# Weighted sums laid out by the columns of the output projection, and a new order of pieces

**Trace summary.** The page is one execution under the profiler, slowest core; times in us unless marked ns, Lnnn a source line. Parts: engine busy times, 40 slices in busy tenths (PEclk is TensorE's granted clock), DMA queues, the critical chain, the costliest instruction groups (busy, mean ns, idle before and its releaser), DMA issues.

```text
span 2469.4 us, 42691 instructions
## 1 busy us (share of the span) xinstructions
PE 1835.1 (74%) x14047; PEld 1288.5 (52%) x14047; DVE 1622.3 (66%) x3113; ACT 1282.2 (52%) x2982; POOL 1291.5 (52%) x1169
## 2 busy tenths in 40 slices
PE   1277877777777777777777777777777786968490
PEld 0155555555555555555555555555555554746370
DVE  8887677777777777777777777777777642311010
ACT  2256555555555555555555555555555544424130
POOL 4654444444444444444444444444444215788787
PEclk6567677777777777777777777777777766989795
DMA  3011000000000111000000000000000001233233
GB/s 98 19 26 23 17 22 21 21 21 21 21 21 22 22 22 22 22 21 21 21 21 21 21 21 21 21 21 21 21 21 19 20 5 41 45 41 42 47 36 33
DMA packets 211005, 64.69 MB, mean 26 GB/s; under 512 B 147590, under 2 KB 202767, under 8 KB 210960
## 3 DMA queue, kind: packets, MB, share of 16 engines
q1 hardware_dynamic: 188386, 47.31, 8.4%
q0 software_dynamic: 22528, 16.79, 4.9%
q10 hardware_dynamic: 46, 0.00, 0.0%
HBM read 34.70 MB, written 29.36 MB: 26 GB/s over the span
## 4 chain that ended last, share of the span: by engine, by line
PE 41%; DVE 23%; issue 13%; POOL 12%; ACT 9%; DVEq 1%; POOLq 0%; DMA 0%; ACTq 0%
PE pb L1047 7%; POOL out_x L1259 7%; PE pa L768 5%; DVE arena L822 4%; PE pa L991 4%; PE pd L1038 3%; PE pa L992 3%; PE pd L1035 3%; ACT arena L942 3%; POOL arena L1249 2%; PE pc L1057 2%; PE pa L1000 2%; POOL arena L498 2%; PE pd L1092 2%; DVE arena L821 1%
## 5 line engine op out<-in xcount | busy, mean ns | idle before, releaser
L1047 PE MATMUL pb<-ident,arena 128*128 128x128 f32 x1536 | 334.4, 337 | 164.1 <-ACT arena L942 149.0
L670 POOL TENSOR_TENSOR arena<-state,c_cross 128x448 f32<-128x448 f32 x128 | 145.4, 1156 | 506.1 <-DVE state L555 358.5
L942 ACT ACTIVATE arena<-pb 128x384 f32<-128x384 f32 x512 | 252.3, 493 | 283.1 <-PE pb L1047 277.3
L1047 PEld LDWEIGHTS pb<-ident,arena 128*128 128x128 f32 x1536 | 207.8, 170 | 334.1 <-issue 198.6
L662 POOL TENSOR_TENSOR arena<-arena,neg_half 128x32 f32<-128x32 f32 x64 | 294.1, 4610 | 108.1 <-DVE arena L532 108.1
L495 POOL TENSOR_TENSOR arena<-arena,eps_t 128x2 f32<-128x2 f32 x128 | 74.7, 583 | 336.3 <-DVE arena L855 203.4
L935 ACT ACTIVATE arena<-pd,arena 128x256 f32<-128x256 f32 x512 | 245.8, 480 | 0.0
L821 DVE TENSOR_REDUCE arena<-pd 128x2 f32<-128x256 f32 x256 | 107.0, 418 | 176.7 <-PE pd L1038 176.6
L1259 POOL DMA_INDIRECT out_x<-arena x128 | 202.0, 1578 | 39.0 <-issue 38.1
L934 ACT ACTIVATE arena<-pd,arena 128x128 f32<-128x128 f32 x512 | 189.1, 369 | 47.4 <-DVE arena L822 46.2
L1038 PE MATMUL pd<-arena 32*128 32x256 f32 x1024 | 199.8, 474 | 0.0
(11 more groups left out here) (244 smaller groups left out, 4371.4 us busy)
## 6 DMA issues: line engine op xcount, KB each, us to landing
arena<-v_rows_scratch SPq DMA_DIRECT2D x512, 8.0 KB
amps_scratch<-arena SPq DMA_DIRECT2D x32, 256.0 KB, 2.0
arena<-amps_scratch SPq DMA_DIRECT2D x32, 256.0 KB, 3.3
x_land<-in_L_attn_query SPq DMA_DIRECT2D x32, 128.0 KB, 2.1
arena<-in_L_attn_query SPq DMA_DIRECT2D x32, 128.0 KB, 2.1
v_rows_scratch<-arena SPq DMA_DIRECT2D x32, 128.0 KB, 1.9
out_x<-x SPq DMA_DIRECT2D x32, 128.0 KB, 1.8
xn_scratch<-xn_d SPq DMA_DIRECT2D x32, 128.0 KB, 1.8
```

Source lines behind the costliest of these rows:

```text
L942: act.activation(p_t[:, s % 8, :], pb[:, 0:384], ACT.Copy).then_inc(S("b_pt"), 1)
L1047: mm = pe.transpose(pb[:, j * P:j * P + P], p_raw[:, s % 3, j * P:j * P + P], ident[:, :])
```

**Timings so far.**

| | before |
|---|---|
| median of 3 runs | 2467.92 us (2467.17 to 2468.36) |
| profiled execution, time | 2471.22 us |
| profiled execution, span | 2469.4 us |
| PE busy | 1835.1 us, 74% |
| DVE busy | 1622.3 us, 66% |
| POOL busy | 1291.5 us, 52% |
| ACT busy | 1282.2 us, 52% |
| granted TensorE clock, mean | 0.728 of full speed |
| chain that ended last | PE 41%, DVE 23%, issue 13%, POOL 12%, ACT 9% |

**Computes.**

```python
qkv = query @ W_qkv.T + b_qkv
...
for c in range(CIRCUITS):                      # 4
    scores = jnp.abs(mod) ** 2 * SCALING       # 8 x 8 per row
    probs = jax.nn.softmax(scores, axis=-1)
    amps = jnp.sqrt(probs + 1e-12)
    ...
    weighted = jnp.einsum('bsij,bsjd->bsid', w, vq)
    co = weighted * coh
    amp = jnp.clip(jnp.abs(co), ERR_MIN, 1.0)
    corrected = amp * jnp.exp(1j * ph)
    final = final + sup_w[c] * corrected
return jnp.real(final).reshape(B, S, E) @ W_out.T + b_out
```

**Change tried.** The weighted sums go to PSUM with the column of the w_out product (tile t and d) outermost and the rows innermost, instead of rows outermost. The clip writes its halves into a tile with one contiguous run of 128 rows for each of the 8 columns, so that each stationary block is contiguous; before, its values lay 8 words apart. The order strings of all four engines change.

```diff
-POOL_ORDER = "A1C1B1C1A6D1C1B1D1"
-ACT_ORDER = "E7A1E1A1E3A1B1E4B1E9B1E3C1A1E3C1E4C1A1E4B1E2A1D1C1D1C1D2B1"
-PE_ORDER = "E4A1E1A1E3B1E7B1E12B1E3D1B1D2C2D2C1"
-DVE_ORDER = "C1A1C1A1C2B1C1B1C1E1C1E1C1A1E1C1A1C1E1C1E1C2E1C1A1C3E1A1C3A2E1B2A3B1A1B1D2B1A1D3A1B1A1C1B1C3D3A1D1A1C1"
+POOL_ORDER = "A1C1B1C1A2C1A4D1B1D1"
+ACT_ORDER = "E7A1E1A1E3A1B1E6B1E6B1E5A1C1E2C1E4C1A1E3B1E3A1D1C1D1C1D1B1D1"
+PE_ORDER = "E4A1E1A1E3B1E7B1E12B1E3B1D3C2D2C1"
+DVE_ORDER = "C1A1C1A1C2B1C1B1E2C2A1C1E1C1E1C1A1C1E1C2E1C1A1C3E1A1C3A2B1E1B1A3B2A1D2B1A1D3A1B1A1B1C4D2A1D2A1C1"
...
-        clipped = first("clipped", [P, 2, 512])
+        clipped = first("clipped", [P, T * DQ, P])
...
-            v.scalar_tensor_tensor(clipped[:, h, :].bitcast(U32), pa[:, h, :].bitcast(U32), SIGN,
-                                   mag[:, h, :].bitcast(U32), ALU.bitwise_and, ALU.bitwise_or).then_inc(S("a_clip"), 1)
+            by_column = lambda a: a.bitcast(U32).rearrange("p (k n) -> p k n", k=T * DQ)
+            v.scalar_tensor_tensor(clipped[:, :, h * 64:h * 64 + 64].bitcast(U32), by_column(pa[:, h, :]), SIGN,
+                                   by_column(mag[:, h, :]), ALU.bitwise_and, ALU.bitwise_or).then_inc(S("a_clip"), 1)
...
+            columns = lambda a: a.rearrange("p (t d g x) -> p g x t d", t=T, d=DQ, g=NGRP // 2)
...
-                    of_row = v_diag[:, n, :].rearrange("p (x d) -> p x d", d=HD)
+                    of_row = v_diag[:, n, :].rearrange("p (x t d) -> p x t d", t=T, d=HD)
                     for q in range(NQ):
-                        mm = pe.matmul(pa[32 * q:32 * q + 32, h, g * 64:g * 64 + 64].rearrange("p (x d) -> p x d", d=DQ),
-                                       amps_t[:, n, :], of_row[:, :, DQ * q:DQ * q + DQ], start=True, stop=True)
+                        mm = pe.matmul(columns(pa[32 * q:32 * q + 32, h, :])[:, g, :, :, :],
+                                       amps_t[:, n, :], of_row[:, :, :, DQ * q:DQ * q + DQ], start=True, stop=True)
...
-            of_tile = clipped[:, :, :].rearrange("p h (n k) -> p (h n) k", k=T * DQ)
...
-                    mm = pe.matmul(pa[:, t, 0:128], of_tile[:, :, t * DQ + d], w_out_t[:, d, :], start=(d == 0), stop=(d == DQ - 1))
+                    mm = pe.matmul(pa[:, t, 0:128], clipped[:, t * DQ + d, :], w_out_t[:, d, :], start=(d == 0), stop=(d == DQ - 1))
```

**Forecast.** The prediction took the kernel as bound by a ring of four engines handing small pieces to each other, none busy all the time. Its terms: 2468 - 15 (w_out product) - 10 (n_max reduction), about 2443 us, range 2412 to 2474.

**After the run.** Faster: a run takes 3.1% less time than it did.

The kernel after takes 2391.24 us (median of 8 runs, 2386.36 to 2394.32) where the kernel before, on the same chip, takes 2468.07 us (2459.06 to 2472.38). The ratio is 0.969, 95% interval 0.968 to 0.970. The profiled execution took 2390.57 us, with a span of 2388.8 us.

What follows compares the result with a forecast made beforehand.

Steps and rivals of the forecast that it cites:

- 15 us from the w_out product: TensorE's w_out product: contiguous stationary blocks give 0.34 to about 0.5 us a sequence, 11 to 17 us over 32; 15 taken.
- 10 us from an earlier n_max reduction: Second n_max reduction on DVE, moved ahead of two products: a third of ACT's 0.97 us wait credited, 10 us over 32.
- The direction: Whole kernel against 2468 us: faster 0.70, within 0.2% 0.10, slower 0.20.
- both rows that I had compared: TensorE: the w_out product's 16 instructions at 4.16 us, and eight of the same shape with a contiguous stationary block at 1.91.
- The scattered PSUM writes: Weighted sums, 3.07 us before a 2.68 us TensorE idle: may get almost twice as slow before the ring of engines feels it.
- it fills a wait, and I count nothing for it: TensorE's last down projection, now ahead of the attention's output transposes: fills a wait, counted as nothing.

**Why the prediction was wrong.**

The prediction was 2443 us (2412 to 2474): 15 us from the w_out product, 10 us from an earlier n_max reduction, nothing from the clock. The kernel took 2391 us, 77 us less than before, outside the range. The direction was right, in part by luck: about 17 of the 77 us came from a term that I had priced.

**The main cause.** The change lets TensorE run more of a sequence at 2.4 GHz. Its granted clock in the loop rose from 0.72 to 0.78, and a sequence fell from 61.45 to 58.84 us. With two levels these means say that it ran at 1.2 GHz for about 34 of 61.4 us before and 26 of 58.8 after. Of the 2.5 us by which the w_out product ends earlier, 0.8 came ahead of the attention's values, 1.1 between them and the attention's output product, and 0.5 in the w_out product, where 0.4 is the layout's at an unchanged clock. What shows that the clock has such a price is a kernel that keeps the layout and the orders of before and only puts useless products (idle products below) into TensorE's waits: it ran at 0.93 and took 2362.7 us, 4.1% less than before and less than the kernel after. With the same products the kernel after took 2360.9 us: the difference of 77 us shrank to 2. That 2 is no measure of the layout, since with the same products the layout alone took 2313.0 us.

**Which part of the change moves the clock.** No part by itself has the gain as its own. The layout alone gave 2.0% (2404.9 us), the four orders alone nothing (ratio 1.002, 1.000 to 1.005), both together 3.1%, and the whole change without TensorE's new order nothing (1.001, 0.998 to 1.004). Of the 2.7 us a sequence that the layout alone saved in its profiled execution (2383.3 us) only 0.4 were the product's; most of the rest came at places that it doesn't touch. With the idle products the orders alone were worth nothing clear of noise (6 us slower).

**The w_out product: right.** I took 15 us. It fell from 4.16 us to 3.61 in the stretch shown and 3.63 on the average, 0.53 x 32 = 17 us. What I didn't see is that contiguity is worth four times that at full clock: 4.19 us strided against 2.05 contiguous, with weight loads of 336 and 192 ns. In the measured kernel most of the product still ran at the low clock (0.55 granted from 1025.9 to 1029.7 us), and so did both rows that I had compared. The Trainium skill ("SBUF — State Buffer", in the note on cachelines of the section on the DMA port swizzle) says that accesses which cross to a new line pay a penalty; the loads at a stride of 32 bytes agree with that at 2.4 GHz, and at 1.2 GHz hardly differ (338 and 333 ns).

**The scattered PSUM writes: right that they don't count.** The weighted sums' instructions start 26.3 ns apart before and after at 1.2 GHz; at 2.4 GHz, in the two kernels with idle products, 15.0 with contiguous and 14.9 with scattered writes. The Trainium skill ("PSUM — Partial Sum Buffer", Specifications) says that any non-contiguous access pattern slows matmuls significantly; here it doesn't, and the measurement decides.

**The n_max reductions: the gain didn't come.** I credited 10 us for moving the second of these reductions ahead of two products on DVE. It came 2.00 us earlier, as read, but the third 2.22 us later, and ACT's wait went from 0.97 us at the one to 2.91 us at the other. The sixth head's turn came 0.52 us later. With the idle products and the old layout it came 0.17 us earlier under the new orders than under the old ones, so I see no gain of the credited size and no loss either. I had seen the third reduction stay behind the sum, and still credited a third of the wait.

**The step that failed: "it fills a wait, and I count nothing for it".** The change moves the last chunk of the down projection from behind the attention's output transposes to ahead of them. It does fill TensorE's wait there. In the kernel after, the transposes behind it take 0.66 and not 1.12 us, the output product 0.71 and not 1.22: 1.1 us a sequence from the attention's values to that product, 36 us over 32, all at 2.4 instead of 1.2 GHz. Another 0.8 us came in the middle of the attention, where the clock's low stretch, at 1.2 GHz, lasted 10.2 us in each sequence before, and after 6.8 us in three of four and 13.7 in the fourth. I had taken every duration as fixed, though the trace of before had the same score products at 1.06 and at 0.60 us:

```profile
1039.89 1.06 PE L1038 MATMUL pd<-arena 32*128 32x256 f32 x4
...
1073.06 0.60 PE L1038 MATMUL pd<-arena 32*128 32x256 f32 x4
```

The place does give this stretch its clock. In the traces without idle products the output product took 1.22 us in all 24 sequences of each of the three kernels with the old place, and 0.71 to 0.88 us in 68 of 72 sequences of the three with the new one. But the place alone doesn't give the time: with the four orders and the old layout the kernel took 2469 us, and with TensorE's order alone changed two executions were 93 us faster than the kernel before on that chip (2456.7 us), at a mean clock of 0.82, and two 7 and 14 us slower, at 0.71 to 0.72. The Trainium skill ("TensorE: Matmul & The Clock Gate", Part 1, What's actually happening) puts it as "the default state is throttled, and activity releases the throttle"; the kernels with idle products agree, with 0.72 going to 0.93.

**What stays open.** Why a change at one place moves the low stretches at others is not shown. The four orders with the layout, but without TensorE's string, fall back to the time of before: against the kernel after, 1.0 us a sequence is lost between the attention's values and its output product, which goes with the place of the down projection, and 1.3 us ahead of the values, for which the traces give no reason. With the idle products, layout and orders together are 48 us slower than the layout alone, at the same mean clock of 0.94. A low stretch behind a wait of 1.89 us is the likely taker of about 1.5 us a sequence against the kernel with the same orders and the old layout; but there the same wait is as long, and no low stretch follows. A clock that never falls wasn't reached (0.93 to 0.99 in the loop).

**What to carry to other kernels.**

Where the page shows a mean TensorE clock well under full speed and the same shape at two durations, don't sum durations as constants: price the change at both levels, and widen the range by what the clock can give or take. To learn what an order or a layout is worth by itself, hold the clock with idle products in the waits and compare there; here 77 us became 2, the layout alone became worth 50, and useless work alone did more than the change. The fastest of the ten kernels, 2313 us, has the new layout, the old orders and the idle products. Then time each part alone as well as all together, since in a loop whose clock falls and rises the parts need not add up; here they didn't with the idle products either.

**What the runs showed of the hardware that I had not expected.**

- Useless work made a kernel faster: 184 small products a sequence took it from 2465.4 us (the kernel before on that chip) to 2362.7.
- The same program settled into two times 4% apart, with granted clocks of 0.82 and 0.71 to 0.72.
- The clock follows the loop in a repeating pattern: nearly every sequence of before took 61.44 us, and after had four lengths in turn, 57.9, 58.0, 59.2 and 60.4 us.
- A fp32 stationary block with its values 32 bytes apart doesn't gain from the full clock: its instructions start 248 ns apart at 1.2 GHz as at 2.4, contiguous ones 223 and 118.
